# Two dense attentions: transposed projections, 48-row stacks in two row halves, and a stream of score maxima

### What is the reference?

```python
# x is one sequence of 1024 tokens; b
qkv = jnp.einsum('bsd,df->bsf', layernorm(X) * ln_w + ln_b, W_in)
Q, K = (_rope(Q), _rope(K))
scores = jnp.einsum('bhqd,bhkd->bhqk', Q, K) / jnp.sqrt(jnp.float32(Dh))
probs = jax.nn.softmax(scores, axis=-1)
ctx = jnp.einsum('bhqk,bhkd->bhqd', probs, V)
out = jnp.einsum('bsd,df->bsf', ctx, W_out) + X
# c
qkv = layernorm(x) @ W_in + b_in
scores = jnp.where(causal, -jnp.inf, jnp.einsum('bhld,bhmd->bhlm', q, k))
attn = jax.nn.softmax(scores / math.sqrt(D), axis=-1)
out = einsum('bhlm,bhmd->bhld', attn, v) @ W_out + b_out
```

### What does the change do?

`stacked_heads` goes. The weights are split into f32r high and low parts by ScalarE and VectorE within the feed-forward ahead. For b the norm's gain goes into the weights and its shift into bias columns, and 512 further weight columns give each channel's rotation partner. The projections of q and k come out transposed, channels on partitions, in ten units (q, k and v by halves) of six f32r passes per output; high and low parts go to a stage, and 48 DMAs copy 16 rows by 2 x 1024 each from it to stacks of 48 rows per head, two heads in one tile (rows 0 and 64 on). Six units come before the first piece, four among the first group's pieces. Row maxima are kept in two f32r parts, turned by a matmul, copied by ScalarE and brought to the stack by DMA. All pieces form one stream: the first group's and 12 (b) or about as large a share (c) of the next before the first step, the rest evenly over the steps up to 19 (b) or 15 (c) before the end, also in each group's last three steps. In c, the second pass has no mask matmul: GpSimd zeroes the masked triangle of the probabilities, which have three buffers there. Score banks are four instead of three, shared with the turns of maxima and outputs. v has 17 columns per head instead of 32.

```diff
+                    weights.scalar_high(act, (i - 6) // 2, loaded, 16 * len(loads))
                 if i < len(items):
...
+                if weights and i in (7, 9):
+                    weights.vector_low(dve, (i - 7) // 2)
...
+    def scalar_high(self, act, k, loaded, count):
+        act.wait_ge(self.loaded, 16)
+        act.wait_ge(loaded, count)
+        scale = 1.0 if self.gain is None else self.gain[:, k:k + 1]
+        self.nc.scalar.activation(self.parts[0][:, k], self.raw[:, k], ACT.Copy, scale=scale).then_inc(self.high_ready, 1)
...
+    def vector_low(self, dve, k):
+        dve.wait_ge(self.high_ready, k + 1)
+        high = self.parts[0][:, k].bitcast(F32)
+        if self.gain is None:
+            self.nc.vector.tensor_tensor(self.parts[1][:, k], self.raw[:, k], high, ALU.subtract).then_inc(self.low_ready, 1)
+        else:
+            self.nc.vector.scalar_tensor_tensor(self.parts[1][:, k], self.raw[:, k], self.gain[:, k:k + 1], high,
+                                                ALU.mult, ALU.subtract).then_inc(self.low_ready, 1)
+        if k == 0 and self.shift is not None:
...
+def dense_attention(nc, sem, tag, d, x, xp, context, arena, ps, ident, halves, maskh, wp, w_out, bias_cols, bias_row, bias_out, rope,
+                    causal, norm):
...
+    UNITS = [("k", 0, 0), ("k", 0, 1), ("q", 0, 0), ("q", 0, 1), ("v", 0, 0), ("v", 0, 1),
+             ("k", 1, 0), ("k", 1, 1), ("q", 1, 0), ("q", 1, 1)]
+    EARLY = 6
...
-        for h in range(g * GROUP, (g + 1) * GROUP):
+        for pair in range(GROUP // 2):
             for t in range(T):
                 keys = (t + 1) * P if causal else S
                 for c in range((keys + BANK - 1) // BANK):
-                    yield h, t, c, min(BANK, keys - c * BANK)
-    PIECES = [list(pieces(g)) for g in range(GROUPS)]
-    NP = len(PIECES[0])
+                    for odd in range(2):
...
+    def due(b):
+        if b <= 0:
+            return FIRST
+        share = steps_before(b) / steps_before(len(ALL) - NS - LEAD)
+        whole = wide_before(FIRST) + share * (wide_before(len(PIECES)) - wide_before(FIRST))
+        e = FIRST
+        while e < len(PIECES) and wide_before(e + 1) <= whole + 1:
+            e += 1
+        return max(e, min(len(PIECES), NP * ((b + LEAD) // NS + 1)))
+    FIRST = NP + round(NP * steps_before(LEAD) / steps_before(NS))
+    DUE = [due(b) for b in range(len(ALL) + 3)]
...
+        @block.sync
+        def _(sp):
+            for blk in range(2):
+                sp.wait_ge(low_ready, 4 * (blk + 1))
+                for h in range(8 * blk, 8 * blk + 8):
+                    if h % GROUP == 0:
+                        sp.wait_ge(ones_ready, h // GROUP + 1)
+                    src = slice(h % 8 * DH, h % 8 * DH + DH)
+                    base = h % 2 * 64
+                    for slot, (first, step) in enumerate(((QH, 1), (QL, 2), (QH, 2))):
+                        sp.dma_start(st[base + slot * DH:base + (slot + 1) * DH, h // 2, :, :].bitcast(F32),
+                                     stage[src, first:first + step + 1:step, :]).then_inc(stack_in[h // 2], 16)
+            for g in range(GROUPS):
+                sp.wait_ge(mT_ready, HALVES * (g + 1))
+                for e in range(GROUP):
+                    h = g * GROUP + e
+                    base = h % 2 * 64 + ROWS
+                    sp.dma_start(st[base:base + 2, h // 2, 0, :].bitcast(F32), mT[2 * e:2 * e + 2, :]).then_inc(m_in, 16)
+            sp.wait_ge(m_in, 16 * H)
...
+            if causal:
+                for b, (g, n, j, c0) in enumerate(ALL):
+                    if on_diagonal(n, j):
+                        for e in range(GROUP):
+                            pool.wait_ge(exp_ready, b * GROUP + e + 1)
+                            block_ = probs[b % PROBS][:, e, c0:c0 + P]
+                            nc.gpsimd.affine_select(block_, block_, [[1, P]], ALU.is_ge, 0.0, base=0,
+                                                    channel_multiplier=-1).then_inc(kept, 1)
...
+            def unit(i):
+                kind, blk, half = UNITS[i]
+                bank = banks_of(i)
+                if i >= 2:
+                    freed_by(i - 2)
+                if kind == "v":
+                    for t in range(half * 4, half * 4 + 4):
+                        passes = [(xs, ws, k) for xs, ws in products(xp, wp) for k in range(K)]
+                        for e, (xs, ws, k) in enumerate(passes):
+                            mm = nc.tensor.matmul(ps[:, bank + t % 4 // 2, t % 2 * D:(t % 2 + 1) * D],
+                                                  xs[:, k, t * P:(t + 1) * P], ws[:, k, QK:3 * D],
+                                                  start=(e == 0), stop=(e == len(passes) - 1))
+                else:
+                    first = (0 if kind == "q" else D) + blk * P
+                    for o, c in enumerate((first, 3 * D + first) if rope is not None else (first,)):
+                        passes = [(ws, xs, k) for ws, xs in products(wp, xp) for k in range(K)]
+                        for e, (ws, xs, k) in enumerate(passes):
+                            mm = nc.tensor.matmul(ps[:, bank + o, :], ws[:, k, c:c + P], xs[:, k, half * BANK:(half + 1) * BANK],
+                                                  start=(e == 0), stop=(e == len(passes) - 1))
+                mm.then_inc(proj_done, 1)
+            def piece(e):
+                h, t, c, wide = PIECES[e]
+                bank = claim(piece_read, e + 1)
+                if e == 0 or PIECES[e - 1][0] // 2 != h // 2:
+                    pe.wait_ge(stack_in[h // 2], 96)
                 diagonal = causal and (t + 1) * P == c * BANK + wide
-                mm = nc.tensor.matmul(ps[:, bank, 0:wide], qs[0:STACK, h, t * P:(t + 1) * P],
-                                      ks[0:STACK, h, c * BANK:c * BANK + wide], start=True, stop=not diagonal)
+                mm = nc.tensor.matmul(ps[:, bank, 0:wide], st[rows(h, ROWS), h // 2, 0, t * P:(t + 1) * P],
+                                      st[rows(h, ROWS), h // 2, 1, c * BANK:c * BANK + wide], start=True, stop=not diagonal)
                 if diagonal:
-                    mm = nc.tensor.matmul(ps[:, bank, wide - P:wide], identb[:], mask[:, 0, :], start=False, stop=True)
+                    for half in range(2):
+                        mm = nc.tensor.matmul(ps[:, bank, wide - P:wide], halves[rows(h, 64), half, :], maskh[rows(h, 64), half, :],
+                                              start=False, stop=(half == 1))
                 mm.then_inc(piece_done, 1)
...
+                    bank = claim(mT_ready, HALVES * g + n + 1)
+                    for c in range(PER):
+                        mm = nc.tensor.matmul(ps[0:2 * GROUP, bank, c * P:(c + 1) * P], mhl[:, n * PER + c, :], ident[:],
+                                              start=True, stop=True)
+                    mm.then_inc(m_turned, 1)
+            for i in range(EARLY):
+                unit(i)
+            for e in range(DUE[0]):
+                if unit_after(e):
+                    unit(unit_after(e))
+                piece(e)
+                if e == NP - 1:
+                    maxima(0)
...
-                        diagonal = causal and j >= PER * n
-                        mm = nc.tensor.matmul(ps[:, bank, c0:BANK], ks[:, h, j * P:(j + 1) * P],
-                                              qs[:, h, n * BANK + c0:(n + 1) * BANK], start=True, stop=not diagonal)
-                        if diagonal:
-                            mm = nc.tensor.matmul(ps[:, bank, c0:c0 + P], identb[:], mask[:, 1, :], start=False, stop=True)
-                        mm.then_inc(st_done, 1)
+                        nc.tensor.matmul(ps[:, ST + i % STS, c0:BANK], st[rows(h, ROWS + 2), h // 2, 1, j * P:(j + 1) * P],
+                                         st[rows(h, ROWS + 2), h // 2, 0, n * BANK + c0:(n + 1) * BANK],
+                                         start=True, stop=True).then_inc(st_done, 1)
                         for p in turns[e]:
-                            piece(b // NS + 1, p)
...
                     for part, columns in enumerate((slice(c0, middle), slice(middle, BANK))):
                         for e in range(GROUP):
-                            mm = nc.tensor.matmul(ps[e * SLOT:(e + 1) * SLOT, OUT + half % OUTS, columns], v[:, j, g * GROUP + e, :],
-                                                  probs[:, (b - 1) % 2, e, columns], start=(j == 0 and part == 0), stop=(ends(b - 1) and part == 1))
+                            mm = nc.tensor.matmul(ps[e * SLOT:e * SLOT + VW, OUT, columns], v[:, j, g * GROUP + e, :],
+                                                  probs[(b - 1) % PROBS][:, e, columns], start=(j == 0 and part == 0),
+                                                  stop=(ends(b - 1) and part == 1))
                         if part:
...
+                    nc.vector.tensor_tensor(v[:, half * 4:half * 4 + 4, :, 0:DH],
```

(206 more changed lines are left out.)

369 lines of the change are left out of this document (153 added, 216 removed).

### Where does the old version spend its time?

How to read it: one execution, slowest core, us unless ns; L and a number is a source line. 1 busy time by engine, 2 the same in 40 slices (tenths; PEclk the granted TensorE clock), 3 DMA queues, 4 the chain that set the end, 5 groups by cost and what they waited for, 6 DMA issues and landing times. The chain is left out here.

```text
span 1621.5 us, 27930 instructions
## 1 busy us (share of the span) xinstructions
PE 1415.8 (87%) x9586; PEld 987.8 (61%) x9586; DVE 1052.4 (65%) x3079; ACT 899.4 (55%) x2572; POOL 445.9 (27%) x738
## 2 busy tenths in 40 slices
PE   2599999999999967968989998898797988899889
PEld 1488888888888753845123333586464865344467
DVE  4699999999999226248888890423265247888241
ACT  2388888888888103318156668343673327255631
POOL 3244444444443112452000000343121442000043
PEclk8799999999999987979589999898797988699999
DMA  4010100000000012000000000003001000000000
GB/s 169 1 30 16 29 15 15 29 15 23 21 16 2 0 36 75 1 3 1 1 1 1 1 1 1 1 1 94 0 2 38 3 3 1 1 1 2 1 1 27
DMA packets 19537, 27.52 MB, mean 17 GB/s; under 512 B 3670, under 2 KB 16742, under 8 KB 19174
## 3 DMA queue, kind: packets, MB, share of 16 engines
q1 hardware_dynamic: 19436, 26.19, 5.1%
HBM read 25.14 MB, written 1.05 MB: 16 GB/s over the span
## 5 line engine op out<-in xcount | busy, mean ns | idle before, releaser
L1780 ACT ACTIVATE btprobs<-ps 128x512 f32<-128x512 f32 x256 | 132.5, 603 | 102.0 <-PE ps L1676 101.9
L1718 DVE TENSOR_REDUCE btlow<-ps 128x1 f32<-128x512 f32 x256 | 159.7, 686 | 21.8 <-PE ps L1643 21.8
L757 ACT ACTIVATE h_probs<-h_probs,h_recip 128x256 f32<-128x256 f32 (+1 forms) x256 | 107.7, 468 | 37.2 <-DVE h_recip L636 33.5
L1780 ACT ACTIVATE ctprobs<-ps 128x512 f32<-128x512 f32 (+3 forms) x192 | 80.1, 497 | 80.8 <-PE ps L1679 63.8
L687 POOL TENSOR_TENSOR xn<-xn,h_cross 128x128 f32<-128x128 f32 x128 | 65.5, 512 | 199.2 <-DVE h_cross L619 199.2
L1643 PE MATMUL ps<-bks,bqs 96*128 96x512 bf16 x256 | 112.6, 445 | 2.8 <-PEq L1440 2.8
L1718 DVE TENSOR_REDUCE ctlow<-ps 128x1 f32<-128x512 f32 (+1 forms) x192 | 95.7, 552 | 24.5 <-PE ps L1646 19.6
L617 DVE SCALAR_TENSOR_TENSOR xn<-h_qkv,h_rs,a_straight 128x128 f32<-128x128 f32 x256 | 108.1, 422 | 2.7 <-POOL h_rs L694 2.7
L1676 PE MATMUL ps<-bqs,bks 99*128 99x512 bf16 x256 | 85.0, 389 | 11.3 <-ACT btprobs L1780 8.4
L694 POOL TENSOR_TENSOR h_rs<-h_ms,a_power 128x2 f32<-128x2 f32 x128 | 90.6, 708 | 10.0
L542 PE MATMUL ps<-ident,h_probs 128*128 128x128 f32 x432 | 72.6, 283 | 18.7 <-ACT h_probs L757 17.8
(11 more groups left out here) (373 smaller groups left out, 3731.9 us busy)
## 6 DMA issues: line engine op xcount, KB each, us to landing
a_w<-in_wqkv SPq DMA_DIRECT2D x16, 384.0 KB, 3.2
a_bias<-in_bqkv SPq DMA_DIRECT2D x16, 192.0 KB, 3.2
a_wo<-in_wo SPq DMA_DIRECT2D x1, 2048.0 KB, 11.7
f_raw<-in_w_gu SPq DMA_DIRECT2D x4, 512.0 KB, 9.9
i_gu<-in_wq_gu SPq DMA_DIRECT2D x1, 1408.0 KB, 7.2
x<-in_x SPq DMA_DIRECT2D x1, 1024.0 KB, 5.4
a_mask<-in_mask_a SPq DMA_DIRECT2D x1, 1024.0 KB, 7.9
f_wda<-in_w_dn SPq DMA_DIRECT2D x1, 1024.0 KB, 8.7
```

Source lines behind the costliest of these rows:

```text
L757: ins = nc.scalar.activation(probs[:, m % 2, c0:c1], probs[:, m % 2, c0:c1], ACT.Copy, scale=recip[:, m % 2, j:j + 1])
L1718: nc.vector.tensor_reduce(low[:, h, t, c:c + 1], ps[:, SCORE + i % SCORES, 0:wide], AX.X, ALU.max, negate=True).then_inc(piece_read, 1)
L1780: nc.scalar.activation(probs[:, b % 2, e, c0:BANK], ps[:, ST + i % STS, c0:BANK], ACT.Exp, scale=float(DH) ** -0.5).then_inc(exp_ready, 1)
```

### What were the times without the change?

| what | value |
|---|---|
| median of 3 runs | 1619.12 us |
| the profiled execution's span | 1621.5 us |
| PE (TensorE matmul) busy | 1415.8 us, 87% |
| PEld (its weight loads) busy | 987.8 us |
| DVE (VectorE) busy | 1052.4 us, 65% |
| ACT (ScalarE) busy | 899.4 us, 55% |
| POOL (GpSimd) busy | 445.9 us, 27% |
| mean granted TensorE clock | 0.923 of full |
| b: first projection, first reduction, last exponential start | 720.0, 774.8, 1016.4 us |
| c: first projection, first reduction, last exponential start | 1318.6, 1369.0, 1535.4 us |

### Did it help?

New time over old: 1.0786, so slower.

The changed kernel takes 1748.63 us (median of 4 runs, 1740.53 to 1757.92) against 1620.53 us before in the same comparison; the ratio is 1.0786 with a 95% interval of 1.0756 to 1.0815. The profiled execution took 1742.73 us, its span is 1740.9 us, and its mean granted TensorE clock is 0.851 instead of 0.923.

What follows compares the result with a forecast made beforehand. Each attention was taken as bound by serial preparation, then by nearly full TensorE and VectorE. Savings 27 + 30 + 20 + 15 less 8 gave 84 us, 1619 - 84 = 1535 us, range 1490 to 1580.

Steps and rivals of the forecast that it cites:

- The price of a step: Attend of b: 45 steps of four reductions plus maxima and outputs at 2.8 us each, 126 us.
- closing step: End of b's attend: 19 steps without pieces at ScalarE's pace, 2.4 us each, 45 us.
- the sum: Attend of b: 44 us pieces, 8 late units, 126 steps, 45 closing steps; 223 us against 243.
- Preparation: Serial chain before each attend: 28 us for b and 20 for c, saving 27 and 30 us.
- The fill: Start of b's attend: 76 pieces at 0.58 us, 44 us, plus about 8 us of VectorE for late rotated units.
- Attend faster by 20 and 15 us: Both attentions: b saves 20 us by filled gaps, fewer copies, overlapping row halves; c 15 us by one mask stream dropped.
- The strongest way to the other side: Both attends: late DMAs and half-pace f32r matmuls add about 60 us each, time near 1650 us; slower had chance 0.04.
- GpSimd's triangle: Masking in c's attend: one of the costs, with feed-forward splits, bias matmuls and shared score banks, together 8 us.

Runs made afterwards that it cites:

- the bf16 variant: Kernel before with its bf16 score matmuls cut to 48 rows in the first pass and 50 in the second: 1784.66 and 1785.29 us against 1621.41 us.

### Why was the prediction wrong?

The forecast was 1535 us, 84 us faster; measured were 1748.63 us, 128 us slower.

- **The main cause: the score matmuls' few rows took TensorE's clock away.** This is the step that failed: the forecast priced a step of b at 2.8 us, with VectorE as the limit, and asked nothing of the clock. With matmuls of 48 and 50 rows the granted clock was 0.50 for 74 us from b's first exponential and 0.52 for 112 us in c, and 0.57 and 0.50 in the last 24 us of each; a step of b took 4.98 us there and 3.24 us at full clock. By the paces at the two levels that is an estimate of 85 us. With all 128 rows in the changed kernel the clock was 1.00 in the steps and the time 1688.97 us, 60 us less, although each step was then 0.2 us slower than with few rows at full clock. With 48 and 50 rows in the otherwise untouched kernel before, the clock fell to 0.50 and the time rose from 1621.41 to 1785 us. Seventeen columns of v instead of 32 in the kernel before changed no clock (1616.67 us). The Trainium skill, "TensorE: Matmul & The Clock Gate", Part 1 on the clock gate, lets the clock follow how busy TensorE has lately been; here the busy share was full at the lower level (25.00 of 25 us), and the measurement decides: the number of rows in use counted too. A full busy share says little by itself: in the kernel before, 25 us of first pieces with 96 rows have it as well, at 0.50, with 43 matmuls.
- **The price of a step was too low at full clock too.** With few rows at full clock a step of b took 3.24 us and a closing step 2.65 us, against 2.8 and 2.4 in the sum and 3.36 and 2.46 in the kernel before. VectorE was not the limit there: it was busy 20.11 of 25 us.
- **Preparation: right.** The forecast gave 28 and 20 us from the first projection to the first piece; measured were 27.1 and 20.1 us, against 54.2 and 50.0 before.
- **The fill: mis-sized.** The sum had 52 us for b's first 76 pieces with the four late rotated units among them, these priced as 8 us of VectorE. From the first piece to the first exponential it took 73.9 us. At half clock such a unit holds TensorE 5 us, in order with the pieces, and VectorE runs dry behind it. With full rows the fill of b is 68.1 us, and 51.3 us once the late units are left out. In c nothing was set aside, and the fill went from 30.1 to 65.0 us. There ScalarE waited 27.8 us for 24 DMAs that were still reading the stage, and for 15 us of it VectorE stood idle behind the late unit in its queue while finished scores waited. With full rows this fill is 63.9 us; with 16 instead of 48 stack DMAs on top it is 45.7 us, and without late units 47.8 us. The two fills' 64 us more ate the preparation's 57 us less.
- **Attend faster by 20 and 15 us: wrong.** The sum's 64 steps of b came to 171 us; from the first exponential to the output projection it took 247.9 us, 46.6 more than before, and c took 55.7 more. Even at full clock with full rows they took 18 and 30 us more than before. The sum credited row halves that overlap. They do overlap (a piece's matmul and one of the second pass both start at 931.98 us, where with full rows they start about 0.23 us apart), but the sum did not ask what they do to the clock. Nor did it price the turn of the maxima: with full rows each of b's three such steps takes 6.9 us instead of 3.45.
- **The strongest way to the other side** had DMAs that arrive late and f32r at half the bf16 pace, near 1650 us. Late DMAs were real in c's fill. The f32r pace was not: 512-column f32r matmuls of full rows start 0.23 us apart at full clock, as the bf16 ones did, 0.22 to 0.25. The measured time lies 99 us above that figure, and neither way had the clock in it.
- **GpSimd's triangle was free**: 0.29 us for one, 16 of 112 us busy, and no instruction waited for it.

The clock came back behind other work than the steps'. The turn of a group's maxima, the first line, is sixteen matmuls of 128 rows on end; behind it, 2 us at a time, the clock is the third number from the right:

```profile
898.06 3.58 PE L1723 MATMUL ps<-ident,btmhl 128*8 128x128 f32 x16 [1.37 <-DVE btmhl L1854]
...
900.00:902.00 2.00, 2.00 (x10) 1.20 (x10) 0.00 (x0) 0.91 (x2) 0.00 (x0) 0.50 0.02 4
902.00:904.00 2.00, 2.00 (x14) 0.72 (x12) 1.17 (x2) 1.80 (x5) 0.00 (x0) 0.79 0.02 4
904.00:906.00 2.00, 2.00 (x19) 0.81 (x15) 1.19 (x3) 0.81 (x3) 0.00 (x0) 1.00 0.05 12
```

Six turns ran at 0.50. Around five of them, those that ended at 820.4, 901.6, 961.0, 1510.6 and 1570.7 us, the clock went to 1.00 within 1.3 us of the last matmul; the turn that ended at 1447.3 us raised nothing.

What stays open: why it then stayed at 1.00 in b (to 1053 us but for 3 us) under matmuls of 48 and 50 rows, and fell again in c; and whether the number of rows acts by itself or by the change between matmuls of few and of all rows, which no run separates. Also open is the rest of the loss: with the clock back by full rows the kernel was still 68 us slower than the one before. No run shows a form of the change that is faster. Everything ahead of b's first projection ran 7 us longer; that wasn't tried.

### What carries over to other kernels?

Before making matmuls shorter in rows, look at the granted clock where they will run: a TensorE that is nearly full at full clock can't afford to be granted half of it, and fewer rows gave that here even at a busy share of 100%. Rows whose one operand is zero kept the clock up, so padding a thin contraction is worth a try; here it cost 0.2 us of a 3.24 us step, since full rows did not overlap. When late work is put into an ordered queue, price what stands behind it: a unit that waits for a buffer still being read stops every piece queued after it (15 us here), and at half clock a unit priced at 2 us of VectorE held TensorE 5 us.

### What did the runs show of the hardware that was not expected?

- The granted clock in the steps depended on the rows of the score matmuls: with 96 and 99 rows it was 1.00, with 48 and 50 rows 0.50 for 74 to 112 us and in the bf16 variant through nearly all of c, and with 128 rows 1.00, also with most rows of the queries zero.
- Few rows did not always bring 0.50: behind the turn that ended at 901.6 us, b's steps ran at 1.00 for nearly 150 us.
- A quarter of the bytes took only 8 us off a wait of 27 us for 24 DMAs of 128 KB; a third of the number at the full size took that wait away, and 18 us off the fill of c.
